# Rotary step with one projection per head, rows exchanged by transfers inside SBUF, and attention image pair by image pair

### Which function is being tuned?

```python
c_q = h @ w_down_q.T                      # (16, 37, 128)
c_kv = h @ w_down_kv.T
q = (c_q @ w_up_q.T).reshape(b, s, 16, 64).transpose(0, 2, 1, 3)
k = (c_kv @ w_up_k.T).reshape(b, s, 16, 64).transpose(0, 2, 1, 3)
v = (c_kv @ w_up_v.T).reshape(b, s, 16, 64).transpose(0, 2, 1, 3)
e, o = q[..., 0::2], q[..., 1::2]         # the same for k
q = stack([e * cos - o * sin, e * sin + o * cos], -1)
attn = softmax(q @ k.T / 8)
out = (attn @ v).transpose(0, 2, 1, 3).reshape(b, s, 1024) @ w_out.T + residual
# then the experts: 32 x (257 x 1024) and 32 x (1025 x 256), 67 MB of weights
```

### What does the change do?

The weights of `up` are no longer doubled: one matmul of 128 rows gives a head pair's queries, another its keys. ScalarE copies both out of PSUM into one of six buffers (`up_out`), two transfers issued by SyncE write the even rows to the odd ones' places and the other way round beside them, VectorE multiplies all 1184 columns with the tables in SBUF, and GpSimd adds in one operation of 592 columns. The zeroed key blocks are gone; each score matmul serves one head. On TensorE, ScalarE and VectorE the order of work is changed.

```diff
+            for n in range(2 * NM):
+                sp.wait_ge(s_raw, n + 1)
+                slot = turns[n % TURNS]
+                for h in range(2):
+                    sp.dma_start(slot[1 - h:128:2, 1, :], slot[h:128:2, 0, :]).then_inc(s_swap[n % TURNS], 16)
+
             sp.wait_ge(s_xq, 4)
             sp.dma_start(r_av[:, :], wvo).then_inc(s_av, 16)
...
+                pool.wait_ge(s_prod, n + 1)
+                a, b = (turns[n % TURNS][:, j, :].rearrange("p (u n) -> p u n", u=2) for j in range(2))
+                pool.tensor_tensor(rot[half][:, m, :, :], a, b, ALU.add).then_inc(s_rot, 1)
...
+            def up_out(half, m):
+
+                n = half * NM + m
+                act.wait_ge(s_up, n + 1)
+                if n >= TURNS:
+                    act.wait_ge(s_rot, n - TURNS + 1)
+                act.activation(turns[n % TURNS][:, 0, :].rearrange("p (u n) -> p u n", u=2),
+                               psum[:, 2 * (n % 2):2 * (n % 2) + 2, 0:HN], ACT.Copy).then_inc(s_raw, 1)
...
             ckv_copies(0)
+            up_out(0, 0)
+            up_out(0, 1)
             round_x(3)
             xq_out(3)
+            up_out(0, 2)
+            up_out(0, 3)
             round_x(4)
...
-                    for j in range(2):
-                        for i in range(2):
-                            last = mm(bank[2 * u + j][64 * i:64 * i + 64, 0:HN], w[:, m, i, 32 * j:32 * j + 64], rhs,
-                                      start=True, stop=True)
-                    last.then_inc(s_up, 1)
+                    last = mm(bank[2 * (n % 2) + u][:, 0:HN], w[:, m, :], rhs, start=True, stop=True)
+                last.then_inc(s_up, 1)
...
-                for g in range(2):
-                    for mq in range(4):
-                        for i in range(2):
-                            b = 2 * (t % 4) + i
-                            m = 4 * g + mq
-                            last = mm(bank[4 + g][64 * i:64 * i + S, mq * 2 * S:(mq + 1) * 2 * S],
-                                      q_rot[half][:, m, b * S:(b + 1) * S], k_bd[half][:, m, :, b * S:(b + 1) * S],
+                for m in range(NM):
+                    for i in range(2):
+                        b = 2 * (t % 4) + i
+                        for par in range(2):
+                            r = slice(64 * par, 64 * par + 64)
+                            last = mm(bank[4 + par][64 * i:64 * i + S, m * S:(m + 1) * S],
+                                      rot[half][r, m, 0, b * S:(b + 1) * S], rot[half][r, m, 1, b * S:(b + 1) * S],
                                       start=True, stop=True)
...
-            up(1, 0)
+            for m in range(NM):
+                up(1, m, fill=m // 4)
+            pe.wait_ge(s_raw, 2 * NM - 1)
+            keep_busy(6, 0)
+            scores(0)
+            scores(1)
             for t in range(4):
-                scores(t)
-                up(1, 2 * t + 1)
-                if t >= 1:
-                    turn_probs(t - 1)
-                if t < 3:
-                    up(1, 2 * t + 2)
...
+                if t:
+                    scores(t + 1)
+                turn_probs(t)
+                values(0, 2 * t)
+                values(0, 2 * t + 1)
+            heads(0, 0)
             scores(5)
...
+            heads(0, 1)
             turn_probs(4)
...
+            heads(0, 2)
             scores(6)
...
+            heads(0, 3)
             turn_probs(5)
...
+            heads(0, 4)
             scores(7)
...
+            heads(0, 5)
             turn_probs(6)
...
+            heads(0, 6)
             turn_probs(7)
             turn_ckv(1)
...
             def rope_products(half, m):
                 n = half * NM + m
...
+                dve.wait_ge(s_swap[n % TURNS], 32 * (n // TURNS + 1))
+                a = turns[n % TURNS].rearrange("p j (w s) -> p j w s", s=S)
+                v.tensor_tensor(a, a, rope_sb.unsqueeze(2).broadcast_to([128, 2, 2 * HB, S]), ALU.mult).then_inc(s_prod, 1)
...
-            for t in range(4):
-                shift(t)
-                rope_products(1, 2 * t + 1)
-                row_sums(t)
-                rotate_second(2 * t + 1)
-                if t < 3:
-                    rope_products(1, 2 * t + 2)
-            shift(4)
+            for m in range(1, NM):
+                rope_products(1, m)
+            shift(0)
+            shift(1)
+            row_sums(0)
             z_odd_out(0, 0)
             z_odd_out(0, 1)
...
+            shift(2)
+            row_sums(1)
             z_odd_out(0, 2)
             z_odd_out(0, 3)
...
+            for t in range(3, NT):
+                shift(t)
+                row_sums(t - 1)
+            row_sums(NT - 1)
             attn_out(0)
```

More of the change, by code:

```diff
@@ L65 @@
 SIDE = 4
+TURNS = 6
 def vit_tower(nc, x, tokw, tables, posr, wd, wup, wvo, w1, w2, sel, out):
@@ L108, in vit_tower @@
         own_block = tab[:, T_BLK:T_BLK + 4]
-        k_bd = [scr1[:, 4736 * h:4736 * (h + 1)].rearrange("p (m i n) -> p m i n", m=NM, i=2) for h in range(2)]
+        rot = [scr1[:, 4736 * h:4736 * (h + 1)].rearrange("p (m u n) -> p m u n", m=NM, u=2) for h in range(2)]
         junk = scr1[:, 9472:9472 + DIN]
-        wuq_sb = scr2[:, 0:H * 96].rearrange("p (m i n) -> p m i n", m=NM, i=2)
-        wuk_sb = scr2[:, 1536:1536 + H * 96].rearrange("p (m i n) -> p m i n", m=NM, i=2)
-        q_rot = [scr2[:, 3072 + 2368 * h:3072 + 2368 * (h + 1)].rearrange("p (m n) -> p m n", m=NM) for h in range(2)]
+        wuq_sb = scr2[:, 0:H * DH].rearrange("p (m n) -> p m n", m=NM)
+        wuk_sb = scr2[:, H * DH:2 * H * DH].rearrange("p (m n) -> p m n", m=NM)
+        turns = [scr2[:, lo:lo + 4 * HN].rearrange("p (j n) -> p j n", j=2)
+                 for lo in (2048, 3232, 4416, 5600, 7808, 8992)]
         tokw_sb = scr2[:, 5440:5440 + KC * D]
@@ L117, in vit_tower @@
         tokw_r = scr2[:, 7808:7808 + KC * D // 2].bitcast(bf16)
[L118 to L121, removed]
+        cq = r_ot[:, :]
         x_sb = [r_av[:, DIN * t:DIN * (t + 1)] for t in range(4)] + [r_lo[:, 0:DIN]]
@@ L220, in vit_tower @@
             "z_turned", "z_turned_out", "latents", "latents_out", "ckv_turned", "ckv_turned_out"))
-        s_up, s_prod, s_rot, s_rotd, s_kbz, s_kbz1 = (sem(n) for n in (
-            "up_done", "rope_products", "rotated", "rotated_second", "k_bd0_zeroed", "k_bd1_zeroed"))
+        s_up, s_raw, s_prod, s_rot = (sem(n) for n in ("up_done", "up_out", "rope_products", "rotated"))
+        s_swap = sems("swapped", TURNS)
         s_sc, s_sub, s_exp, s_rs, s_pn, s_pt, s_pte = (sem(n) for n in (
@@ L246, in vit_tower @@
         s_cd = sem("ckv_first_out")
[L248 to L254, removed]
         block = ctx.enter_context(nc.Block())
@@ L270, in _ @@
             sp.dma_start(wd_sb, wd).then_inc(s_wd, 16)
-            sp.dma_start(scr2[:, 0:3072], wup).then_inc(s_wup, 16)
+            sp.dma_start(scr2[:, 0:2 * H * DH], wup).then_inc(s_wup, 16)
             def load_w1(e, g, c, lo=0, hi=GE):
@@ L291, in _ @@
                     load(0, 0, c, 0, SCRATCH)
+            for n in range(2 * NM):
[3 more added lines that the diff above has]
+                    sp.dma_start(slot[1 - h:128:2, 1, :], slot[h:128:2, 0, :]).then_inc(s_swap[n % TURNS], 16)
             sp.wait_ge(s_xq, 4)
             sp.dma_start(r_av[:, :], wvo).then_inc(s_av, 16)
-            sp.wait_ge(s_sc, 2 * NT)
+            sp.wait_ge(s_sc, NT)
             for load in (load_w1, load_w2):
@@ L377, in _ @@
             pool.memset(prob[:, :, :, S:64], 0.0).then_inc(s_pool0, 1)
[L379 to L383, removed]
             pool.wait_ge(s_pool0, 2)
-            zero_k(0, s_kbz)
             pool.memset(pm_w[:, :], 0.0).then_inc(s_pool0, 1)
@@ L392, in rotate @@
                 n = half * NM + m
-                if n == NM:
-                    pool.wait_ge(s_proj, TD)
                 if n:
[L396 to L406, removed]
+                    pool.wait_ge(s_rot, n)
+                pool.wait_ge(s_prod, n + 1)
+                a, b = (turns[n % TURNS][:, j, :].rearrange("p (u n) -> p u n", u=2) for j in range(2))
+                pool.tensor_tensor(rot[half][:, m, :, :], a, b, ALU.add).then_inc(s_rot, 1)
             def normalise(t):
@@ L415, in _ @@
             rsqrt(1, xr_s[:, 0:3], xv[:, 0:3])
-            pool.wait_ge(s_wq, 1)
-            zero_k(1, s_kbz1)
             rsqrt(2, rr[:, 0:6], vars2[:, 0:6])
@@ L421, in _ @@
                 rotate(0, m)
-                if m == 3:
-                    pool.wait_ge(s_rot, rotated(3))
+                if m == 2:
+                    pool.wait_ge(s_rot, 3)
                     rsqrt(4, rr[:, 6:10], vars2[:, 6:10])
-            rotate(1, 0)
-            for t in range(4):
-                rotate(1, 2 * t + 1)
-                pool.wait_ge(s_rot, rotated(NM + 2 * t + 1))
-                normalise(t)
-                if t < 3:
-                    rotate(1, 2 * t + 2)
-            for t in range(4, NT):
+            for m in range(NM):
```

(169 more changed lines are left out.)

### What does the profiler show before the change?

The page is one execution under the profiler, slowest core; times in us unless marked ns, Lnnn a source line. Parts: engine busy times, 40 slices in busy tenths (PEclk is TensorE's granted clock), DMA queues, the critical chain, the costliest instruction groups (busy, mean ns, idle before and its releaser), DMA issues.

```text
span 290.2 us, 4974 instructions
## 1 busy us (share of the span) xinstructions
PE 246.7 (85%) x2048; PEld 141.3 (49%) x2048; DVE 109.6 (38%) x241; ACT 69.5 (24%) x136; POOL 68.5 (24%) x79
## 2 busy tenths in 40 slices
PE   0388997999999999999999798989686589489974
PEld 0366553656666665455752444453162155065452
DVE  2778579499966403535630221120020023020012
ACT  4762661403336443322131101010100100000100
POOL 8152587879931300110305000000000000000000
PEclk9999999999999999999999999999699799689999
DMA  6999430000000599911709999999999999999922
GB/s 221 422 407 410 163 155 2 0 3 2 0 2 0 190 416 411 400 66 15 282 2 323 413 364 384 408 379 407 392 407 401 380 407 403 379 404 412 387 84 90
DMA packets 19748, 75.39 MB, mean 260 GB/s; under 512 B 976, under 2 KB 1776, under 8 KB 19472
## 3 DMA queue, kind: packets, MB, share of 16 engines
q1 hardware_dynamic: 19248, 74.72, 66.7%
q10 hardware_dynamic: 480, 0.39, 0.4%
HBM read 74.06 MB, written 0.66 MB: 257 GB/s over the span
## 4 chain that ended last, share of the span: by engine, by line
PE 43%; DMA 27%; SPq 11%; DVE 9%; POOL 4%; issue 3%; ACT 2%; DVEq 0%; POOLq 0%
DMA w_ring<-in_w 25%; PE psum L858 6%; SPq L274 5%; PE psum L795 5%; PE psum L1103 4%; SPq L287 3%; PE psum L849 3%; PE psum L872 3%; PE psum L1133 3%; PE psum L712 3%; DMA tab<-in_tables 2%; DVE w_ring L1276 2%; PE psum L1041 2%; PE psum L816 2%; SPq L279 2%
## 5 line engine op out<-in xcount | busy, mean ns | idle before, releaser
L1103 PE MATMUL psum<-w_ring,r_av 128*32 128x512 f32 x256 | 34.8, 678 | 13.5 <-DMA w_ring<-in_w 13.5
L1518 DVE COPY r_p<-psum 128x512 f32<-128x512 f32 x16 | 11.1, 691 | 82.8 <-PE psum L1124 82.8
L690 ACT ACTIVATE r_p<-psum 128x512 f32<-128x512 f32 x16 | 9.4, 597 | 114.3 <-PE psum L1103 107.2
L1133 PE MATMUL psum<-w_ring,r_p 128*32 128x256 f32 x512 | 30.0, 381 | 1.2 <-DMA w_ring<-in_w 1.2
L712 PE MATMUL psum<-tab 128*128 128x256 f32 x96 | 27.4, 422 | 0.2 <-DVE r_ot L1276 0.2
L1103 PEld LDWEIGHTS psum<-w_ring,r_av 128*32 128x32 f32 x256 | 7.7, 117 | 35.1 <-issue 19.5
L712 PEld LDWEIGHTS psum<-tab 128*128 128x128 f32 x96 | 18.7, 209 | 11.3 <-issue 8.4
L1133 PEld LDWEIGHTS psum<-w_ring,r_p 128*32 128x32 f32 x512 | 16.0, 109 | 14.0 <-issue 5.5
L1276 DVE TENSOR_TENSOR w_ring<-psum,tab 128x592 f32<-128x592 f32 x24 | 18.2, 770 | 8.6 <-PE psum L795 8.5
L795 PE MATMUL psum<-w_ring 128*64 128x296 f32 x128 | 19.3, 422 | 1.9 <-DVE w_ring L1276 1.9
L858 PE MATMUL psum<-r_ot,r_av 128*128 128x296 f32 x64 | 19.7, 435 | 0.4 <-ACT r_ot L589 0.4
(11 more groups left out here) (168 smaller groups left out, 333.6 us busy)
## 6 DMA issues: line engine op xcount, KB each, us to landing
w_ring<-in_w SPq DMA_DIRECT2D x27, 2048.0 KB, 22.7
w_ring<-in_w SPq DMA_DIRECT2D x4, 1536.0 KB, 19.0
w_ring<-in_w SPq DMA_DIRECT2D x4, 512.0 KB, 11.0
r_z<-in_w SPq DMA_DIRECT2D x1, 2048.0 KB, 7.6
r_av<-in_x SPq DMA_DIRECT2D x4, 384.0 KB, 4.7
w_ring<-in_wup SPq DMA_DIRECT2D x1, 1536.0 KB, 10.8
r_av<-in_wvo SPq DMA_DIRECT2D x1, 1536.0 KB, 6.5
w_ring<-in_tokw SPq DMA_DIRECT2D x1, 768.0 KB, 7.3
```

What stands on the lines that cost most here:

```text
L1103: last = mm(bank[b0 + n][32 * j:32 * j + 32, :], stage[:, g, 128 * c + 32 * j:128 * c + 32 * j + 32], w1_ring[:, GE * g + j, c * HID + n * ...
L1133: last = mm(bank[3][32 * j:32 * j + 32, 0:D], hT[:, k, 32 * j:32 * j + 32], w2_ring[:, GE * g + j, k * D:(k + 1) * D], start=False, stop=( ...
L1518: v.tensor_copy(hT[:, 4 * k:4 * k + 4, :].rearrange("p k n -> p (k n)"), bank[2][:, :]).then_inc(s_the, 1)
```

### How long did it take before?

| what | value |
|---|---|
| time, median of 3 runs | 292.89 us (291.3 to 293.16) |
| profiled execution | 292.05 us, span 290.2 us |
| busy over the span | PE 246.7 us, DVE 109.6 us, ACT 69.5 us, POOL 68.5 us |
| query or key projection of one head pair, four calls (`up`, L795) | 1.18 to 1.22 us |
| two 128-wide matmuls of 296 columns (L858) | 1.26 us |
| one product of 592 elements out of PSUM (L1276) | 0.77 us |
| rotation sums of one head pair on POOL (L399, two L406) | 0.81 and 1.70 us |
| second half projected from / first scores start | 54.93 us / 56.99 us |
| turning the probabilities of one image pair (L830) | 0.88 to 0.96 us |
| first expert matmul / last expert matmul | 149.65 us / 283.7 us |
| granted clock, 36 to 142 us | 1.00 |
| granted clock, 205 to 210 us, after PE sat idle for 3.59 us | 0.50 |

### What did the forecast say?

Attention, ahead of the experts, was taken as bound by a ring across engines. First heads matmul from 94.3 to about 112 us, then 36 us against 18.2 to the second half's values, made about +36 us: 331 us, range 314 to 347.

### What happened to the run time?

Slower: a run takes 15.5% more time than it did.

The changed kernel took 337.48 us (335.99 to 338.99, 4 runs) against 292.1 us of the kernel before (4 runs): a ratio of 1.155 (95% interval 1.147 to 1.163), 45 us slower. Its profiled execution took 338.5 us with a span of 336.7 us.

What follows compares the result with a forecast made beforehand.

Steps and rivals of the forecast that it cites:

- A ring in the pair loop: First half's pair loop: shift, row sums, scores and values wait on one another across engines, about 9.1 us a turn.
- The make-up of a turn: Pair loop, us: scores 2.2, shift 1.6, row sums 1.05, normalise 1.35, turn and copy 1.5, values 1.3.
- The clock: Attention: some more time on top of about +36 us if idle gaps lower the clock; no size given.
- The scores of the second half among the heads: Three scores each wait, 9.5 us a pair; first heads to second half's values 36 us against 18.2.
- The rotation stage: Ahead of the scores: latents about 2 us later, eight head pairs at about 1.6 us, first shift at 74 us.
- The way to the other side: Attention: ring shorter than read, TensorE and GpSimd work bounds, cheaper rotation leaves 285 us; faster by over 1%: 0.03.
- One for one to the end: From attention through the experts: what attention loses moves the kernel's end by the same amount.

### Why was the prediction right, and where its terms were off?

The prediction was 331 us (314 to 347), slower; the kernel took 337.48 us. The main cause is the order of the work, not the new way of rotating: with the old order put back around the new rotation the kernel took 303.5 us, so that 34 of the 45 us are the order's and about 12 the rotation's. That the forecast came so near is in part luck: the first heads matmul was put at 112 us and came at 125.2, 13 us later, while the stretch from there to the second half's values was put 4 us too long.

- **A ring in the pair loop.** It was argued that the row sums of a pair stand behind the next pair's shift on VectorE, that this shift needs scores which TensorE issues only after the values of the pair before, and that a turn therefore goes through all engines one after the other, 9.1 us (its six terms add up to 9.0). Right: a turn took 9.72 us. With nothing but the scores issued two pairs ahead and the lists adapted, copy and values left the ring, a turn fell to 6.87 us and the kernel to 321.4 us. A shorter ring remained there: turn, scores, shift, row sums and normalising, 1.62, 1.31, 1.50, 1.19 and 1.25 us from start to start.
- **The make-up of a turn.** Scores were estimated at 2.2 us, since there are twice as many matmuls; they took 1.24 us at half clock and 0.80 us at full clock, where half as many had taken 1.23 us at full clock before the change. Against that, turning and values took 1.68 and 2.34 us instead of the 0.96 and 1.27 us taken from the kernel before. The errors nearly cancel, which is luck.
- **The clock.** "Some more if the idle gaps lower the clock" was said without a size. The granted clock was 0.52 from 76 to 125 us, where TensorE waited 4.0 us in each turn. With unneeded matmuls in the waits it was 0.94 from 88 to 120 us, a turn took 7.46 us and the kernel 327.3 us: a size of about 10 us within the order as changed. The Trainium skill ("TensorE: Matmul & The Clock Gate", Part 1) has the clock at 1.2 GHz after idling and 2.4 GHz when busy. The trace agrees with the two levels: the values of a turn took 2.34 us where the granted clock was about 0.5, and 1.27 us where it was near 1.
- **The scores of the second half among the heads.** Counted as 36 us from the first heads matmul to the second half's values; measured 32.2 us (18.2 before). Three scores of 1.25, 0.80 and 0.80 us instead of 2.2 each make 3.75 us, as much as the difference; the wait until the probabilities could be turned, counted as 4.4 us, was 4.0 to 4.3.
- **The rotation stage.** This term failed in size: the first shift was put at 74 us and came at 83.7. The second half's latents were thought 2 us later, for ScalarE's copies alone. With the clock at 1.00 from 36 to 48 us they were (53.8 us in the run with the scores two pairs ahead, 51.9 before the change), but in the profiled run of the changed kernel the clock fell to 0.72 there and they came at 57.0, 5.1 us later. The transfer, taken as 2.5 us without a row behind it, landed in 2.1 us in the median. The eight head pairs were put at 1.6 us each; the eight products took 17.98 us, 2.25 us each. A sum on GpSimd was estimated at 1.3 us; alone it took 1.44 us, but 2.46 us beside VectorE, and the product 2.61 instead of 1.38; that the two would hold each other up had no place in the sum. So a head pair was hardly cheaper on GpSimd than the 2.5 us before the change; the saving on TensorE, put at 2.4 to 1.26 us a head pair, lay beside the path. With the sums moved to VectorE the products took 1.38 us throughout. The Trainium skill ("SBUF — State Buffer", SBUF: two separate sides) states that VectorE with two inputs in SBUF and GpSimd take turns on one pair of ports, one blocking the other for a whole instruction. The trace agrees that they hinder each other; the pace of 2.6 us is a little under the 1.38 + 1.44 = 2.82 us that strict turns would take, and there the measurement decides.
- **The way to the other side.** The rival had the ring shorter than read and the cheaper rotation leaving 285 us. Neither held: even in the old order the new rotation was 1.040 times the time before.
- **One for one to the end.** Right: the first expert matmul moved by 46.4 us and the end of the span by 46.5.

What stays open: the 34 us are not divided exactly between ring, clock and the rotations' place ahead of the scores. Issuing the scores two pairs ahead gave 16 us at low clock, and filling the waits 10 us in the unchanged ring; both together were not run, and how far the two gains overlap was not measured. Nor was the old rotation run in the new order, so that the split into 34 and 12 us is read with the new rotation in place. After the same wait of 3.6 us TensorE's clock fell in three of the five profiled runs with the new rotation and stayed up in two; why was not looked for.

### What carries over to other kernels?

Before reordering a loop over several in-order engines, follow one item through every engine's list and ask which step of the next item must come first on each; if the answer leads back to the start, the loop runs at the sum of its steps, whatever the engines' busy shares say. Here each engine had less than half its time filled (from 76 to 125 us the fullest, TensorE and VectorE, were each busy 21 of 49 us), and issuing one step two items ahead took 9.72 us a turn to 6.87. Then follow the item once more: a second, shorter ring was left. Price work moved to SBUF with both engines running on it: two durations measured alone (1.38 and 1.44 us) hardly overlapped (a pace of 2.6 us).

### What did the runs show of the hardware that was not expected?

- 64 score matmuls with 64 rows and 37 columns took 0.80 us at full clock, where 32 with 128 rows and 74 columns took 1.23 us.
- GpSimd and VectorE on SBUF operands nearly exclude each other: 2.61 and 2.46 us instead of 1.38 and 1.44. Normalising on GpSimd suffered too, 2.2 to 2.6 us instead of 1.20, when the old order put products beside it; the products there kept a median of 1.39 us.
- A transfer of 148 KB inside SBUF landed 2.1 us after its issue in the median (1.9 to 3.8). The Trainium skill ("SBUF — State Buffer", The DMA setup-cost knee) gives every transfer a roughly fixed cost of about 2 us; the median here is that plus little. In the second half, with six buffers, VectorE waited for it only ahead of the first product (3.8 us).
- The granted clock did not fall the same way each time. TensorE waited 3.6 us for ScalarE ahead of 36 us in all five profiled runs with the new rotation; from 36 to 48 us the clock was 0.64, 0.68 and 0.72 in three of them and 1.00 in two, and the second half's latents came at 57.0 to 58.4 us in the three and at 53.2 and 53.8 us in the two.
